# Four softmax heads at a time, turned by VectorE and SBUF transfers in place of TensorE

## The diff under test

Groups 0 to 2 (steps 0 to 11) are no longer turned by TensorE. VectorE transposes 32 x 32 blocks of the probabilities (`shuffle`), and 16 SBUF to SBUF transfers for each group put the blocks in their places (`move`). Only group 3 keeps TensorE transposes. The tail of the values is kept whole in fp32 and multiplied from 32 rows for each head, where the kernel before split values and tail probabilities in high and low fp32r parts, two for each pair over 128 rows. The values are made by a whole fp32 product instead of three fp32r products of split operands, so context and value weights are no longer split. All inputs but gamma and beta come packed in one array, in the order of their loads, with x in two halves ahead of the value weights of layer 0. Waits are put ahead of single matmuls, one semaphore for each kind of work; the orders of all engines and the owners of the PSUM banks are new. `attend` does four heads at once, and most of the projections stand behind the last scores.

```diff
+SHUFFLED = 3
+RANGES = (((0, NT),), ((0, NT),), ((0, NT),), ((0, 2), (2, NT)))
+SUMS = ((0, 1), (2, 3))
+
+PACKED = (("first", KD * D + KD * JZ), ("wq0", KD * D), ("x0", KD * N // 2), ("x1", KD * N // 2), ("wv0", KD * D),
+          ("wk0h", KD * HALF), ("wq0h", KD * HALF), ("wk1h", KD * HALF), ("wv0h", KD * HALF), ("wv1h", KD * HALF),
+          ("mask", J), ("wq1h", KD * HALF), ("wo0h", PAIRS // 2 * D), ("wo1h", PAIRS // 2 * D))
...
     "tensor": """
...
+        warm, keys0 0, keys0 1, mix 0, mix 1, scores0 0, scores0 3, scores0 2, scores0 1, values0_main,
+        values0_tail, turn0 0, turn0 1, turn0 2, turn0 3, keys 0, keys 1, y 0, y 1, keys 2, keys 3, queries 0,
+        queries 1, scores 0 0, queries 2, scores 1 0, scores 0 1, queries 3, scores 1 1, scores 2 1, scores 2 0,
+        scores 3 0, scores 3 1, scores 4 0, scores 4 1, queries 4, scores 5 1, queries 5, scores 5 0,
+        scores 6 1, values_tail, values 0, scores 7 1, scores 6 0, scores 8 1, scores 7 0, scores 8 0,
+        scores 9 0, queries 6, values 1, queries 7, scores 9 1, scores 10 0, scores 11 0, scores 10 1,
+        scores 11 1, scores 12 0, attend 0 0, keep 0, keep 1, scores 12 1, project 0 3, project 0 2,
+        project 0 1, scores 13 0, project 1 3, scores 14 0, scores 13 1, project 1 0, scores 14 1, project 0 0,
+        scores 15 0, project 1 1, project 1 2, scores 15 1, attend 1 0, turn 12, turn 13, turn 14, project 3 3,
+        project 3 2, project 3 0, project 2 2, project 2 0, project 2 3, turn 15, attend 3 0, attend 3 1,
+        attend 2 0, project 3 1, project 7 0, project 2 1, project 6 1, project 7 1, project 4 1, project 5 0,
...
+            def move(g):
+
+                for t in range(NT):
+                    sp.wait_ge(*done("shuffle", g * NT + t))
+                for item in readers_before(g):
+                    sp.wait_ge(*done(*item))
+                for a in range(BLOCKS):
+                    for b in range(BLOCKS):
+                        sp.dma_start(pt[b * TR:(b + 1) * TR, g % 2, a], blocks[a * TR:(a + 1) * TR, g % 2, b])\
+                          .then_inc(moved[g], 16)
...
+            for name, n in PACKED:
+                src = packed[at:at + P * n].rearrange("(p n) -> p n", p=P)
+                if len(into[name].shape) == 3:
+                    src = src.rearrange("p (k n) -> p k n", k=into[name].shape[1])
+                sp.dma_start(into[name], src).then_inc(loaded[name], 16)
+                at += P * n
...
+            def shuffle(s):
+                g, t = divmod(s, NT)
+                dve.wait_ge(*done("norm", s))
+                if t == 0 and g >= 2:
+
+                    dve.wait_ge(moved[g - 2], 16 * BLOCKS * BLOCKS)
+                elif s < RING:
+                    dve.wait_ge(probs_blank, RING)
+                dve.transpose(blocks[:, g % 2, :, t].rearrange("p b h n -> p h b n"),
+                              probs[:, s % RING, :].rearrange("p (h b n) -> p h b n", h=HG + 1, b=BLOCKS))\
+                   .then_inc(made["shuffle"], 1)
...
+            def mix_first(m):
+                pe.wait_ge(loaded["wq0"], 16)
+                free_bank("mix", m)
+                for k in range(KD):
+                    pe.wait_ge(*done("keys0_out", k))
+                    last = pe.matmul(bank_of("mix", m)[:, 0:J], wq0_s[:, k, m * P:(m + 1) * P], keys0[:, k, :],
+                                     start=k == 0, stop=k == KD - 1)
+                last.then_inc(made["mix"], 1)
...
+                pe.wait_ge(loaded[f"wv{h}h"], 16)
                 free_bank("values", h)
-                product(bank_of("values", h)[:, :], [tuple(c[:, k, :] for c in ctx_s) for k in range(KD)],
-                        [tuple(w[:, k, h * HALF:(h + 1) * HALF] for w in wv_parts) for k in range(KD)])\
-                    .then_inc(values_ready, 1)
+                whole(bank_of("values", h)[:, :], lambda k: ctx[:, k, 0:JM], lambda k: wv_s[:, h, k, :])\
+                    .then_inc(made["values"], 1)
...
-            def attend_tail(dst, g, pair, cols):
-
-                pe.matmul(dst, v_tail_hi2[pair][:, g, :], pt_tail[pair][:, cols], start=True, stop=False,
-                          skip_group_check=True)
-                pe.matmul(dst, v_tail_rest[pair][:, g, :], pt_tail[pair][:, cols], start=False, stop=False,
-                          skip_group_check=True)
...
+            def attend(g, r):
+                tiles = range_tiles(g, r)
+                n = (tiles.stop - tiles.start) * P
+                if g < SHUFFLED:
+                    pe.wait_ge(moved[g], 16 * BLOCKS * BLOCKS)
+                else:
+                    pe.wait_ge(*done("tail_out", g, r))
+                if (g, r) == (0, 0):
+                    pe.wait_ge(*done("values_tail_out"))
+                rows = [bank_of("attend", g, r, pair) for pair in range(2)]
+                for pair in range(2):
+                    free_bank("attend", g, r, pair)
+
+                def turned(part, h):
+                    return pt[part, g % 2, :, tiles, h, :].rearrange("p b t n -> p t b n")
+
+                for h in range(HG):
+                    part, a = slice(h * TR, (h + 1) * TR), h % 2
+                    pe.matmul(rows[h // 2][pair_rows(a), 0:n], v_tail[part, g, :], turned(part, HG),
+                              start=True, stop=False, skip_group_check=True)
+                if g >= SHUFFLED:
+                    for t in range(*RANGES[g][r]):
+                        pe.wait_ge(*done("turned_out", g * NT + t))
+                pe.wait_ge(*done("values_out", g // 2))
+                for h in range(HG):
+                    cols = slice((HG * g + h) * DK, (HG * g + h + 1) * DK)
+                    last = pe.matmul(rows[h // 2][pair_rows(h % 2), 0:n], v_main[:, cols], turned(slice(0, P), h),
+                                     start=False, stop=True, skip_group_check=True)
+                last.then_inc(made["attend"], 1)
...
+            def project(p, t):
+
+                g, r = p // 2, range_of(p // 2, t)
+                cols = slice(t * P, (t + 1) * P)
+                n, at = sums_place(t)
+                dst = bank_of("acc", n)[:, at * D:(at + 1) * D]
+                (c_hi, c_lo), (w_hi, w_lo) = cT, wo_s
+                pe.wait_ge(*done("attend_hi", g, r, p % 2))
+                pe.wait_ge(*done("wo_hi", p // 2))
+                pe.matmul(dst, c_hi[:, p, cols], w_hi[:, p, :], start=False, stop=False, skip_group_check=True)
+                pe.wait_ge(*done("wo_lo", p // 2))
+                pe.matmul(dst, c_hi[:, p, cols], w_lo[:, p, :], start=False, stop=False, skip_group_check=True)
+                pe.wait_ge(*done("attend_lo", g, r, p % 2))
+                pe.matmul(dst, c_lo[:, p, cols], w_hi[:, p, :], start=False, stop=True, skip_group_check=True)\
+                  .then_inc(made["project"], 1)
...
-        layouts = {"xT": np.ascontiguousarray(x[b, first::ROW_STEP].T), "ctxT": np.ascontiguousarray(ctx[b].T),
-                   "causal": causal, **shared}
...
+        layouts = {"packed": np.concatenate([np.ascontiguousarray(parts[name]).reshape(-1) for name, _ in PACKED]),
+                   "gamma": np.asarray(inputs["L1_xattn_ln_gamma"]), "beta": np.asarray(inputs["L1_xattn_ln_beta"])}
```

More of the change, by code:

```diff
@@ L132, in bank_before, with range_of, sums_place, takers @@
     return users[at - 1] if at else None
-def cross_attention(nc, xT, ctxT, causal, wq0T, wk0, wv0, wq, wk, wv, wo, gamma, beta, out):
+def range_of(g, t):
+    return next(r for r, tiles in enumerate(RANGES[g]) if t in range(*tiles))
+def sums_place(t):
+    return next((n, tiles.index(t)) for n, tiles in enumerate(SUMS) if t in tiles)
+def takers(user):
+    kind, at = user[0], user[1:]
+    return {
+        "warm": lambda: (), "fill": lambda n: (),
+        "keys0": lambda m: (("keys0_out", m),), "mix": lambda m: (("mix_out", m),),
+        "values0_main": lambda: (("values0_main_lo",),), "values0_tail": lambda: (("values0_tail_lo",),),
+        "scores0": lambda t: (("exp0", t),),
+        "turn0_main": lambda: (("turn0_main_lo",),),
+        "turn0_tail": lambda: (("turn0_tail_lo",),),
+        "y": lambda m: (("y_add", m),),
+        "keys": lambda g: (("keys_lo", g),), "values": lambda h: (("values_out", h),),
+        "values_tail": lambda: (("values_tail_out",),), "queries": lambda p: (("queries_lo", p),),
+        "scores": lambda s, pair: (("exp", s, pair),),
+        "turn": lambda s: (("turned_out", s),), "tail": lambda g, r: (("tail_out", g, r),),
+        "attend": lambda g, r, pair: (("attend_lo", g, r, pair),),
+        "acc": lambda n: tuple(("centre", t) for t in SUMS[n]),
+    }[kind](*at)
+def readers_before(g):
+    if g == 0:
+        return tuple(("keys", other) for other in range(G))
+    if g == 1:
+        return ("values", 0), ("values", 1), ("values_tail",)
+    return (("attend", g - 2, len(RANGES[g - 2]) - 1),)
+def cross_attention(nc, packed, gamma, beta, out):
     es = ExitStack()
@@ L146, in split, with from_early @@
```

(108 more changed lines are left out.)

967 lines of the change are left out of this document (450 added, 517 removed), and 3 rows, old and new, of the table FIRST_BANKS.

## The program it belongs to

```python
# x (4, 1024, 256), ctx (4, 154, 256)
q, k, v = left @ Wq, right @ Wk, right @ Wv                  # layer 0, D = 256
y = softmax(q @ k.T * d ** -0.5) @ v + left
Qh, Kh, Vh = heads(y @ W_Q), heads(ctx @ W_K), heads(ctx @ W_V)   # layer 1, 16 heads of 64
attn = softmax(Qh @ Kh.T / 8 + mask)                         # mask: key j > query i gets -1e9
x = y + (attn @ Vh) @ W_O
out = (x - mu) * rsqrt(var + 1e-5) * ln_gamma + ln_beta
```

## The kernel as it stood

| what | before |
|---|---|
| median of 3 runs | 102.06 us (101.37 to 102.07) |
| span of the profiled execution, core 4, the slowest | 99.4 us |
| spans of the 8 cores | 96.3 to 99.4 us |
| PE busy | 86.2 us (87%) |
| ACT busy | 66.2 us (67%) |
| DVE busy | 59.8 us (60%) |
| POOL busy | 48.1 us (48%) |
| DMA | 6.63 MB, 5064 packets |

### Its profile

How to read it: one execution, slowest core, us unless ns; L and a number is a source line. 1 busy time by engine, 2 the same in 40 slices (tenths; PEclk the granted TensorE clock), 3 DMA queues, 4 the chain that set the end, 5 groups by cost and what they waited for, 6 DMA issues and landing times.

```text
span 99.4 us, 1643 instructions; the slowest of 8 cores (96.3 to 99.4 us)
## 1 busy us (share of the span) xinstructions
PE 86.2 (87%) x526; PEld 67.7 (68%) x526; DVE 59.8 (60%) x143; ACT 66.2 (67%) x213; POOL 48.1 (48%) x62
## 2 busy tenths in 40 slices
PE   5972999498769999999989999999999999999800
PEld 5952959195547977878965589855999649795800
DVE  1000013698956869659794978766777718358581
ACT  5020004899796998989899989967999788371100
POOL 5999000066950145968613994684055582503030
PEclk9999589999999999999999999999999999999998
DMA  1989899995100000000000000000000000000113
GB/s 26 225 133 337 162 242 364 385 309 187 53 0 0 3 3 0 0 0 7 0 0 0 0 0 0 0 7 3 0 3 0 0 0 0 7 0 0 49 56 106
DMA packets 5064, 6.63 MB, mean 67 GB/s; under 512 B 320, under 2 KB 3264, under 8 KB 5056
## 3 DMA queue, kind: packets, MB, share of 16 engines
q1 hardware_dynamic: 5056, 6.53, 22.9%
HBM read 6.00 MB, written 0.52 MB: 66 GB/s over the span
## 4 chain that ended last, share of the span: by engine, by line
PE 61%; DMA 13%; ACT 10%; issue 5%; DVE 4%; SPq 3%; POOLq 1%; DVEq 0%; POOL 0%
PE scores L789 14%; DMA wq_raw<-wq_dram 13%; PE acc L789 12%; PE job L789 9%; PE turned_main L936 8%; PE job L966 6%; PE job L996 2%; PE job L947 2%; PE job L949 2%; ACT pt_tail L406 2%; DVE keys_lo L637 2%; PE turned_main L789 2%; ACT keys_hi L406 2%; ACT v_tail_hi L406 1%; ACT exps L503 1%
## 5 line engine op out<-in xcount | busy, mean ns | idle before, releaser
L354 POOL TENSOR_TENSOR probs<-exps,inv_sums 128x512 f32<-128x512 f32 (+1 forms) x32 | 21.7, 702 | 20.9 <-DVE inv_sums L670 20.8
L503 ACT ACTIVATE exps<-scores,neg_max 128x154 f32<-128x154 f32 x64 | 24.2, 390 | 2.9 <-DVE neg_max L664 1.7
L664 DVE TENSOR_REDUCE neg_max<-scores 128x2 f32<-128x308 f32 x32 | 15.1, 476 | 6.8 <-PE scores L789 6.2
L360 POOL TENSOR_TENSOR cT_lo<-pt_main,cT_hi 128x512 fp32r<-128x512 f32 x4 | 5.1, 1277 | 16.6 <-ACT cT_hi L406 16.6
L503 ACT ACTIVATION_READ_ACCUMULATOR exps<-scores,neg_max 128x1 f32 x64 | 13.0, 204 | 0.0
L789 PE MATMUL scores<-keys_hi,qT_hi 128*128 128x308 f32 x32 | 11.6, 363 | 0.8 <-ACT exps L503 0.6
L789 PEld LDWEIGHTS scores<-keys_hi,qT_hi 128*128 128x128 f32 x32 | 6.1, 190 | 6.1 <-issue 3.4
L936 PE MATMUL turned_main<-ident,probs 128*128 128x128 f32 x64 | 9.8, 276 | 0.2 <-ACT pt_main L406 0.2
L789 PE MATMUL scores<-keys_lo,qT_hi 128*128 128x308 f32 x32 | 9.7, 304 | 0.0
L789 PE MATMUL scores<-keys_hi,qT_lo 128*128 128x308 f32 x32 | 9.7, 303 | 0.0
L936 PEld LDWEIGHTS turned_main<-ident,probs 128*128 128x128 f32 x64 | 7.4, 140 | 2.8 <-issue 2.0
(11 more groups left out here) (136 smaller groups left out, 214.2 us busy)
## 6 DMA issues: line engine op xcount, KB each, us to landing
pt_main<-wk_dram SPq DMA_DIRECT2D x2, 512.0 KB, 11.0
wq_raw<-wq_dram SPq DMA_DIRECT2D x2, 512.0 KB, 13.4
pt_main<-wv_dram SPq DMA_DIRECT2D x2, 512.0 KB, 12.4
wo_raw<-wo_dram SPq DMA_DIRECT2D x2, 512.0 KB, 13.5
x_cols<-xT_dram SPq DMA_DIRECT2D x1, 512.0 KB, 7.9
out_dram<-yT SPq DMA_DIRECT2D x4, 128.0 KB, 1.8
wk_s<-wk_dram SPq DMA_DIRECT2D x1, 256.0 KB, 3.2
wq_s<-wq0T_dram SPq DMA_DIRECT2D x1, 256.0 KB, 6.9
```

Of the source, the lines that this page charges most:

```text
L354: last = pool.tensor_tensor(dst, exps[:, s % RING, :, first:first + width], inv_sums[:, t, :].unsqueeze(2).broadcast_to([P, HG, width]), A ...
L360: return pool.tensor_tensor(dst, whole, hi.bitcast(F32), ALU.subtract)
L503: last = act.activation(exps[:, s % RING, h, :], bank_of("scores", s, pair)[:, a * J:(a + 1) * J], ACT.Exp, bias=neg_max[:, t, h:h + 1], a ...
L664: dve.tensor_reduce(neg_max[:, t, 2 * pair:2 * pair + 2], two, AX.X, ALU.max, negate=True)\
```

## A guess before measuring

The prediction took loads and order to bound the start and TensorE the kernel from the queries to the last projection. Start, middle and end summed as 102.1 - 6.5 - 3 - 1 = 91.6 us, rounded to 91.5, range 87 to 97 us.

## On the chip

The kernel now needs 14.9% less time.

The kernel after took 87.73 us (median of 4 runs, 86.44 to 88.57) against 102.06 us: a ratio of 0.851, 95% interval 0.843 to 0.859, or 14 to 16 us less. The forecast was 91.5 us. The ratio leaves out two of the four runs of the kernel after, 88.05 us (the one that was profiled) and 88.57 us, which lie over 1.5% above its fastest; by the ratio the kernel after is at 86.9 us (0.851 x 102.06).

A forecast was written before the change was run, and what follows sets the result against it.

The forecast's parts named there:

- Bound: Whole kernel: TensorE bounds it from the queries to the last projection, busy 15.64 of 16 us in the middle window.
- Start: Before the queries: wq copy off ScalarE's early list and x loaded earlier; queries begin near 22 us, 6 to 7 us sooner.
- Turns: Middle: twelve turns leave TensorE, each about 0.6 us of its stream, so 7 us go.
- Tails: Middle: fp32 tails take about 1.00 us per pair instead of 0.56 us, +3.5 us over 8 pairs.
- Values: Middle, on TensorE: whole fp32 values add about 0.6 us.
- Transfers: Moves of the transposed blocks: they run on idle DMA queues, with no time added in the sum.
- VectorE: Middle: VectorE gains twelve block transposes, estimated at 0.8 us each, and has room at 12.88 of 16 us.
- The slower kernel that the forecast feared: Block transposes of 2 us or more hold up VectorE's maxima, adding some 15 us, ending near 106 us; chance of slower 0.04.
- End: Last 9.4 us, with 4.12 us of TensorE work: finer waits give at most 1 us.

## Afterwards

### Why the prediction was wrong

The forecast was faster, by 10.5 us to 91.5 us, in a range of 87 to 97 us. The direction was right, and so were the two places of the gain. The measured gain was 14 to 16 us; the ratio of 0.851 puts the kernel after at 86.9 us, just below the range. The main cause of the gain is two things: the first queries product begins 7.9 us sooner (27.25 to 19.34 us, median core), and the middle, from there to the last projection product, is 6.0 us shorter (65.36 to 59.37 us), because TensorE no longer turns twelve of sixteen tiles. The step of the forecast that failed is the price of the fp32 tails, +3.5 us, which came out at -0.6 us.

- **Bound.** "TensorE bounds the kernel from the queries on" was right. In the kernel before it is busy 15.64 of 16 us in the middle, and with the turns put back (in orders and banks made for them) it is busy 63.62 of 63.83 us. What was added there reached the time: with the turns back the middle was 4.5 us longer and the time 5.3 us (ratio 0.903 against 0.851). So did what was added ahead of it: with one rounding put back at the start, the queries began 4.4 us later and the time was 4.1 us longer (0.891).
- **Start, forecast -6 to -7 us, came out at -7.9 us (-9.5 us on the slowest core, 28.72 to 19.24 us, of which the forecast spoke): under-sized.** The forecast saw ScalarE's rounding of wq, which waited for its load ahead of the first exponentials. With this one rounding put back alone in the kernel after, the start grew by 4.4 us. It saw the earlier x, but not what packing the loads gives: with the loads unpacked (and the first one in two) the first scores began at 9.4 instead of 7.7 us and the queries 1.7 us later. These two make 6.1 of the 7.9 us, if they simply add. The forecast had no term for what lies between y, the output of the first layer, and the queries: from the start of y's last product to the queries 4.8 us passed before and 2.2 us after, on the median core. Before, the queries began 0.1 us after VectorE had finished the low part of y (what its rounding to fp32r leaves over), on every core; core 4:

```profile
25.48 1.07 PE L906 MATMUL turned_main<-pt_main,ctx 128*32 128x256 f32 x16 [0.93 <-DVE keys_lo L637]
26.75 1.86 DVE L588 TENSOR_TENSOR yT_lo<-yT,yT_hi 128x512 fp32r<-128x512 f32 x2
28.72 0.47 PE L789 MATMUL job<-yT_hi,wq_hi 128*128 128x512 f32 x1 [0.93 <-issue]
```

  After, they begin 0.7 to 1.1 us before it is finished, since the waits stand ahead of single matmuls, and on the median core VectorE begins its addition for y 0.3 us before y's last product starts and not 1.5 us after. How these share the gain was not separated. ScalarE's lighter load alone is not it: three roundings added there cost the start 0.1 us. In the old kernel the order of the first softmax did not pay by itself: with it, the first scores came 3.0 us sooner and the queries 1.0 us later, because on three cores ScalarE then waited for the value weights with the first turned tile ready (3.40 us on one of them), and on the other five TensorE took 2.42 us for eight matmuls that took 1.29 us on those three.
- **Turns, forecast -7 us: a little less.** The middle takes 63.83 us with the turns on TensorE, and 57.53 us without them and without the wait for their transfers (12 of 16 transfers): 6.3 us, or twelve at 0.53 us. The forecast took 0.6 us each.
- **Tails, forecast +3.5 us, came out at -0.6 us: this is the step that failed.** The forecast priced fp32 tails by the pair, at the 1.00 us that the pair's main products take. But four heads' tails lie on four strips of 32 rows, and issued together they take 1.02 us for all four, where before two pairs took 2 x 0.56 = 1.12 us. Three whole groups at 1.02 us and the two halves of the fourth at 0.59 us make 4.2 us after, against 4.8 us before (six pairs at 0.57 us, four half ones at 0.36 us). With tails and main products issued pair by pair, which is the only change, a pair's tails took 1.00 us again, and the middle grew by 3.0 us. Two tails take as long as four, so the four share one pass. The page TensorEngine Tiling (Array Packing) of the Trainium skill, section Key Properties, says that tiles operate independently and different tiles can run their matmuls in parallel; the trace agrees, 1.02 us for four products on 32 rows each and 1.00 us for two.
- **Main products, no term in the forecast.** Four heads' main products take 1.86 us when issued together, two pairs took 2 x 1.00 us: -0.8 us in all.
- **Values, forecast +0.6 us: right.** From the start of one half of the values, with three score products behind it, to the next product 2.14 us pass with the fp32 product (in the kernel with the turns put back, 42.49 to 44.63 us) and 1.81 us before (40.38 to 42.19 us): +0.7 us for both halves.
- **The product of the values' tails, no term.** Its 1.0 us of TensorE stood ahead of the queries and stands in the middle now. The start gained nothing by that, since the queries waited for the low part of y with TensorE idle for 0.93 us.
- **Transfers, forecast free on idle queues: wrong.** The data moved beside the work, but SyncE issues 48 transfers at 0.63 us one by one, and the attend of group 1 waited for the last of its 16 (1.93 us on the slowest core). With 12 of 16 transfers the middle fell by 1.8 us. On the slowest core the low clock behind the wait cost 1.5 us more, in the attend's main products alone (3.44 instead of 1.94 us).
- **VectorE, forecast 0.8 us for a block transpose: right,** 0.82 us measured. The slower kernel that the forecast feared, with transposes of 2 us or more, did not come.
- **End, forecast -1 us: wrong by 1.2 us,** 5.27 to 5.48 us.

Middle in sum: -6.3 (turns), -0.6 (tails), -0.8 (main products), +0.7 (values), +1.0 (the tails' product moved in) and +1.8 (transfers) make -4.2 us. TensorE's idle time in the middle fell by 0.8 us (64.39 us busy of 65.41 before, 63.62 of 63.83 with the turns put back). That makes -5.0 us; measured are -6.0 us. The last 1.0 us is in the kernel with the turns put back too, whose middle is 1.5 us below that of before; what it comes from was not separated.

Over all, on the median core, the start was 1.4 us better than forecast, the tails 4.1 us, the main products 0.8 us, the idle time 0.8 us, and 1.0 us stays open; turns, transfers, the moved product, values and the end were 0.7, 1.8, 1.0, 0.1 and 1.2 us worse. Many of these cancel, and that is luck: with the tails priced right the forecast would have been 87.4 us, half a microsecond from the 86.9 us, with transfers, end and start still wrong. The cores also lie closer now: the queries begin at 25.6 to 28.7 us before and at 18.8 to 19.7 us after.

### What to carry to other kernels

Where TensorE is full, work that only re-arranges data pays what it takes there when an engine with room can do it, but count the issues of the transfers behind it: a queue that issues 16 small ones per tile group hands over the last one late. Price a matmul on part of the array together with its neighbours, since products on different strips of rows can share one pass, if they are issued next to each other. Look in every in-order list for work that waits for a load ahead of work that is ready; one such rounding cost 4.4 us here. Then look for the next wait behind it: in the old kernel, where the same list went on to wait for another load, the new order alone brought nothing.

### What the hardware showed

A transfer of 80 KB between two places in SBUF took 0.59 us of SyncE's queue for its issue and a median of 2.1 us to land. After TensorE had waited 1.9 us for one of them the granted clock was 0.60 and then 0.55, of 1.00 before (2.4 GHz; 0.50 is the 1.2 GHz level), and an attend's main products took 3.44 instead of 1.94 us; on the one core that did not wait ahead of it they took 1.94 us too. Six cores that waited 0.9 to 2.3 us kept the full speed all the same, so the length of the wait alone does not tell whether the clock falls. In the kernel before with its start reordered, two cores took 2.42 us for eight matmuls that took 1.29 us on others, while the profile showed a granted clock of 1.00: a slow stretch is better read from the time of equal matmuls than from the clock alone.
